# Two stacked tanh recurrences on one core: another order of VectorE's work, and a wait of ScalarE moved

## The diff under test

In the loop over both layers VectorE interleaves them: a layer's sum of half 0 stands ahead of the other layer's difference of half 1, and each layer's sum of half 1 ahead of its own difference of half 0. The difference of layer 1's half 1 is thereby made in the next step, the last one after the loop. Counts at the start are shifted by one for that half. ScalarE waits for GpSimd's use of the states behind the fp16 tanh of half 0 instead of ahead of it. The turns with one layer alone keep their order.

```diff
--- before.py
+++ after.py
@@ -131,6 +131,10 @@
         def steps_done(turn, u):
             return turn * U + (u + 1)
 
+        def states_before(l, h):
+
+            return 1 if (l, h) == (1, 1) else 0
+
         def chunks_done(c):
             return (c + 1) * U
 
@@ -217,7 +221,7 @@
 
             def add_states(c, part):
                 now = PARTS[part]
-                wait_apart(tanh_done[1][-1], steps_done(c + 1, now.stop - 1))
+                wait_apart(tanh_done[1][-1], steps_done(c + 1, now.stop - 1) + states_before(1, 1))
                 wait_apart(h_used[0][part], used(0, c, part))
                 nc.gpsimd.tensor_tensor(chunk(c)[:, :, now, :], chunk(c)[:, :, now, :], h_chunk[1][:, :, now, :],
                                         ALU.add).then_inc(h_used[1][part], U)
@@ -242,7 +246,8 @@
             for h in range(H):
                 pool.sem_inc(z_ready[1][h], U)
                 pool.sem_inc(sum_ready[1][h], U)
-                pool.sem_inc(tanh_done[1][h], U)
+            pool.sem_inc(tanh_done[1][0], U)
+            pool.sem_inc(h_ready[1][1], U)
             pool.wait_ge(x_first_loaded, 16)
             split_x0(0)
 
@@ -255,8 +260,13 @@
             for l in L:
                 pool.wait_ge(h0_hi, l + 1)
                 for h in range(H):
-                    nc.gpsimd.tensor_tensor(h_part[l][0][:, half(h), LO, :], start[:, half(h), :],
-                                            h_part[l][0][:, half(h), HI, :], ALU.subtract).then_inc(h_ready[l][h], l * U + 1)
+                    if (l, h) == (1, 1):
+                        nc.gpsimd.tensor_copy(h_chunk[l][:, half(h), U - 1, :],
+                                              start[:, half(h), :]).then_inc(tanh_done[l][h], U + 1)
+                    else:
+                        nc.gpsimd.tensor_tensor(h_part[l][0][:, half(h), LO, :], start[:, half(h), :],
+                                                h_part[l][0][:, half(h), HI, :],
+                                                ALU.subtract).then_inc(h_ready[l][h], l * U + 1)
 
             turn(0, layer1=False)
             pool.wait_ge(x_rest_loaded, 16)
@@ -281,13 +291,13 @@
 
             def step(l, turn, u):
 
-                for part, now in enumerate(PARTS):
-                    if u == now.start:
-                        act.wait_ge(h_used[l][part], steps_done(turn, u))
                 for h in range(H):
                     act.wait_ge(sum_ready[l][h], steps_done(turn, u))
                     nc.scalar.activation(h_part[l][(u + 1) % 2][:, half(h), HI, :], z_sum[l][:, half(h), :], ACT.Tanh,
                                          scale=1.0 / WSCALE)
+                    for part, now in enumerate(PARTS):
+                        if (h, u) == (0, now.start):
+                            act.wait_ge(h_used[l][part], steps_done(turn, u))
                     nc.scalar.activation(h_chunk[l][:, half(h), u, :], z_sum[l][:, half(h), :], ACT.Tanh,
                                          scale=1.0 / WSCALE).then_inc(tanh_done[l][h], 1)
 
@@ -359,31 +369,44 @@
                 dve.reg_mov(registers[u % 2], steps_done(turn, u))
                 return dve.snap(registers[u % 2])
 
-            def steps(layers, turn, behind=None):
-
-                due = count(turn, 0)
+            def total(l, h, u, now):
+                dve.wait_ge(z_ready[l][h], now)
+                nc.vector.tensor_reduce(z_sum[l][:, half(h), :], z_terms(l, h, u), AX.XY,
+                                        ALU.add).then_inc(sum_ready[l][h], 1)
+
+            def remainder(l, h, u, made):
+                dve.wait_ge(tanh_done[l][h], made)
+                part = h_part[l][(u + 1) % 2]
+                nc.vector.tensor_tensor(part[:, half(h), LO, :], h_chunk[l][:, half(h), u, :],
+                                        part[:, half(h), HI, :], ALU.subtract).then_inc(h_ready[l][h], 1)
+
+            def lone_step(l, turn, u):
+                for h in range(H):
+                    total(l, h, u, steps_done(turn, u))
+                for h in range(H):
+                    remainder(l, h, u, steps_done(turn, u) + states_before(l, h))
+
+            for u in range(U):
+                lone_step(0, 0, u)
+                split_layer1(u)
+
+            with dve.Fori(1, C) as c:
+                due = count(c, 0)
                 for u in range(U):
                     now = due
-                    for l in layers:
-                        for h in range(H):
-                            dve.wait_ge(z_ready[l][h], now)
-                            nc.vector.tensor_reduce(z_sum[l][:, half(h), :], z_terms(l, h, u), AX.XY,
-                                                    ALU.add).then_inc(sum_ready[l][h], 1)
-                        if l == layers[-1] and u + 1 < U:
-                            due = count(turn, u + 1)
-                        made = h_part[l][(u + 1) % 2]
-                        for h in range(H):
-                            dve.wait_ge(tanh_done[l][h], now)
-                            nc.vector.tensor_tensor(made[:, half(h), LO, :], h_chunk[l][:, half(h), u, :],
-                                                    made[:, half(h), HI, :],
-                                                    ALU.subtract).then_inc(h_ready[l][h], 1)
-                    if behind:
-                        behind(u)
-
-            steps((0,), 0, behind=split_layer1)
-            with dve.Fori(1, C) as c:
-                steps(L, c)
-            steps((1,), C)
+                    total(0, 0, u, now)
+                    remainder(1, 1, (u - 1) % U, now)
+                    total(0, 1, u, now)
+                    remainder(0, 0, u, now)
+                    total(1, 0, u, now)
+                    remainder(0, 1, u, now)
+                    total(1, 1, u, now)
+                    if u + 1 < U:
+                        due = count(c, u + 1)
+                    remainder(1, 0, u, now)
+            remainder(1, 1, U - 1, C * U + states_before(1, 1))
+            for u in range(U):
+                lone_step(1, C, u)
 
         @block.tensor
         def _(pe):
```

## The computation

```python
def layer(x, h0, Wx, Wh, b):
    xw = einsum('ntd,dh->nth', x, Wx) + b
    def step(prev_h, xw_t):
        next_h = tanh(prev_h @ Wh + xw_t)
        return next_h, next_h
    return all states of scan(step, h0, xw by time)

x = x + layer(x, cond, L0_Wx, L0_Wh, L0_b)
x = x + layer(x, cond, L1_Wx, L1_Wh, L1_b)
```

## Baseline

| what | value |
|---|---|
| time, median of 3 runs | 3669.18 us (3668.82 to 3669.33) |
| time of the profiled execution | 3667.91 us |
| its span | 3665.8 us |
| granted TensorE clock, mean | 0.997 |
| TensorE matmul busy | 3633.4 us (99%) |
| VectorE busy | 2315.0 us (63%) |
| ScalarE busy | 2035.0 us (56%) |
| GpSimd busy | 704.3 us (19%) |
| step matmuls L414, busy | 3384.0 us, 131072 of 176 ns each |
| idle before L414, ended by DVE h_wide L377 | 14.9 us |
| sums L370, each | 170 ns |
| differences L377, each | 167 ns |
| tanh L289 and L291, each | 198 ns and 190 ns |

### Its profile

One profiled execution on the slowest core, in us unless ns is written; L12 is line 12 of the kernel. 1 busy time (PEld: TensorE's weight loads), 2 busy tenths in 40 slices (PEclk: granted clock), 3 DMA queues, 4 the chain that ended last, 5 costly groups with the idle time before them and its releaser, 6 DMA issues.

```text
span 3665.8 us, 329194 instructions
## 1 busy us (share of the span) xinstructions
PE 3633.4 (99%) x139553; PEld 3621.4 (99%) x139553; DVE 2315.0 (63%) x16424; ACT 2035.0 (56%) x16401; POOL 704.3 (19%) x2958
## 2 busy tenths in 40 slices
PE   7999999999999999999999999999999999999998
PEld 7999999999999999999999999999999999999998
DVE  6666666666666666666666666666666666666665
ACT  5555555555555555555555555555555555555554
POOL 2121112111211121111111121112111211121111
PEclk9999999999999999999999999999999999999998
DMA  3000000000000000000000000000000000000000
GB/s 140 0 0 0 0 0 0 0 0 0 23 0 0 0 0 0 0 0 0 0 23 0 0 0 0 0 0 0 0 0 23 0 0 0 0 11 0 6 3 4
DMA packets 3970, 21.24 MB, mean 6 GB/s; under 512 B 472, under 2 KB 1008, under 8 KB 3312
## 3 DMA queue, kind: packets, MB, share of 16 engines
q1 hardware_dynamic: 3952, 20.99, 1.4%
HBM read 12.60 MB, written 8.39 MB: 6 GB/s over the span
## 4 chain that ended last, share of the span: by engine, by line
PE 98%; ACT 1%; DVE 1%; issue 0%; DMA 0%; SPq 0%; POOL 0%; POOLq 0%; ACTq 0%
PE banks L414 91%; PE banks L399 7%; PE banks L393 1%; ACT h_wide L289 0%; DVE h_wide L377 0%; ACT h_chunk L291 0%; DVE z_sum L370 0%; DMA w_f_h<-wh 0%; DVE w_part_h L334 0%; DVE w_part_x L334 0%; SPq L148 0%; SPq L153 0%; ACT w_part_h L276 0%; DVE b_rest L327 0%; SPq L157 0%
## 5 line engine op out<-in xcount | busy, mean ns | idle before, releaser
L414 PE MATMUL banks<-h_wide,w_part_h 128*128 128x32 f16 x131072 | 3384.0, 176 | 17.8 <-DVE h_wide L377 14.9
L414 PEld LDWEIGHTS banks<-h_wide,w_part_h 128*128 128x128 f16 x131072 | 3365.3, 96 | 26.9 <-DVE h_wide L377 18.1
L289 ACT ACTIVATE h_wide<-z_sum 128x4 f16<-128x4 f32 x8192 | 1624.7, 198 | 1624.1 <-DVE z_sum L370 1623.7
L377 DVE TENSOR_TENSOR h_wide<-h_chunk,h_wide 128x4 f16<-128x4 f32 x8192 | 1364.9, 167 | 1069.6 <-ACT h_chunk L291 944.5
L291 ACT ACTIVATE h_chunk<-z_sum 128x4 f32<-128x4 f32 x8192 | 1554.7, 190 | 0.0
L370 DVE TENSOR_REDUCE z_sum<-banks 128x4 f32<-128x16 f32 x8192 | 1267.9, 170 | 274.4 <-PE banks L414 252.3
L209 POOL TENSOR_TENSOR x_part<-x_next,h_chunk 128x32 f16<-128x32 f32 x512 | 129.4, 253 | 2744.6 <-ACT h_chunk L291 2744.6
L399 PE MATMUL banks<-x_part,w_part_x 128*128 128x64 f16 x8224 | 280.6, 193 | 0.0
L399 PEld LDWEIGHTS banks<-x_part,w_part_x 128*128 128x128 f16 x8224 | 265.4, 98 | 0.0
L222 POOL TENSOR_TENSOR X<-X,h_chunk 128x32 f32 (+1 forms) x512 | 129.1, 252 | 78.1 <-ACT h_chunk L291 25.6
L214 POOL TENSOR_TENSOR x_part<-x_sum,x_part 128x32 f16<-128x32 f32 x512 | 129.3, 253 | 74.0
(11 more groups left out here) (17 smaller groups left out, 10.3 us busy)
## 6 DMA issues: line engine op xcount, KB each, us to landing
X<-x_t SPq DMA_DIRECT2D x1, 8064.0 KB, 27.3
out_t<-X SPq DMA_DIRECT2D x3, 2048.0 KB, 7.5
w_f_x<-wx SPq DMA_DIRECT2D x4, 512.0 KB, 4.5
w_f_h<-wh SPq DMA_DIRECT2D x4, 512.0 KB, 5.7
out_t<-X SPq DMA_DIRECT2D x1, 1024.0 KB, 4.3
out_t<-X SPq DMA_DIRECT2D x1, 512.0 KB, 2.7
out_t<-X SPq DMA_DIRECT2D x1, 256.0 KB, 2.0
X<-x_t SPq DMA_DIRECT2D x1, 128.0 KB, 4.2
```

The lines of the kernel that those rows point to most:

```text
L289: nc.scalar.activation(h_part[l][(u + 1) % 2][:, half(h), HI, :], z_sum[l][:, half(h), :], ACT.Tanh, scale=1.0 / WSCALE)
L377: nc.vector.tensor_tensor(made[:, half(h), LO, :], h_chunk[l][:, half(h), u, :], made[:, half(h), HI, :], ALU.subtract).then_inc(h_ready[l ...
L414: last = nc.tensor.matmul(banks[:, at:at + NW], w_part["h", l][:, k, w, m * P:(m + 1) * P], h_wide[l][odd][:, k, :], start=(hk, m % MH, k, ...
```

## Forecast, written ahead of the run

TensorE was taken as the bound, at 0.79 us a step once unstalled: 118 us saved if all stalls go gives 3551 us; with about a quarter of that kept by the late difference, 3580 us, range 3543 to 3640.

## On the chip

The edit saved 1.7% of the run time.

The changed kernel took 3605.61 us (median of 4 runs, 3604.7 to 3608.41) against 3669.0 us for the kernel before in the same job: ratio 0.9829, 95% interval 0.9812 to 0.9846. It is 63.4 us faster; 89 us had been predicted.

The account below looks back on a forecast made before the run.

Parts of the forecast that it names:

- TensorE's hidden stalls: Two-layer loop: gaps of some 60 ns in weight issue leave TensorE "busy"; 6 weight loads in 0.1 us instead of 8.
- A ring through VectorE's order: Sum, tanh, both differences, other layer's first sum: 0.87 us against TensorE's 0.79; the change leaves a 0.77 us ring.
- ScalarE's moved wait touches one step in four and has slack: ScalarE's wait for GpSimd, moved behind half 0's fp16 tanh: claimed to have slack; no time was put on it.
- The ceiling of 118 us: Gain if all TensorE stalls in the loop go: about 4,064 steps at 0.029 us each, giving 3551 us.
- A quarter of the stalls kept by the late last difference: Last difference comes about 0.17 us later, behind the sum; a stall of 0 to 0.02 us a step may stay.
- The lone steps and the projections unchanged: Outside the two-layer loop: the 32 lone steps and the projections were to stay as they are.

## Review

### Why the prediction was right in direction and range, and 26 us too low

**The main cause.** TensorE, the bound engine, could run a step in 0.800 us. In the old order the work between two steps' sums (sum, tanh, differences of both halves, and then the other layer's sum) formed a ring through VectorE of 0.804 us, with no slack at all. In eight of the 32 steps of a turn the tanh in that ring had two semaphores to wait for, which put an instruction of 61 ns ahead of it and made the ring 0.87 us. The new order takes the next sum ahead of the last difference, so that the ring opens and has some 0.1 us of slack; and the moved wait takes the 61 ns away. The order alone took 3605.92 us and the moved wait alone 3614.84, against 3668.37 before, so they save 62.5 and 53.5 us; both together took 3605.61. The gains overlap, they don't add. With the wait on 20 instead of 8 tanh a turn the old order lost 99.1 us and the new one 2.1.

If each of the eight had cost its full 61 ns, that would be 8 x 0.061 x 127 = 62 us. That this is near the 63.4 of the whole change is chance, for taking just these instructions away gave 53.5. By the lengths of the steps, six of the eight gave back some 57 ns each, and the two at the turn's start only about 52 ns together. The rest of what the new order brings, about 9 us more, is mainly the 4 ns of each ordinary step. The new order moves two sums, the one ahead of the other layer's last difference and a layer's second sum ahead of its own first difference. No run parts the two; that the first of them opens the ring is argued from the timeline.

**TensorE's hidden stalls, read from gaps in the weight loads under 99% busy: right.** The turns went from 26.24 to 25.74 us with no change in the work.

**A ring through VectorE's order, which the change opens: right, but it was priced from the wrong step.** The prediction took 0.87 us for the ring from one stretch of the trace, and 0.77 for the chain of sum, tanh and first difference that would be left. That stretch held a tanh with the extra instruction. Undisturbed the ring took 0.804 us in most steps, and the chain that is left takes 0.70, so it leaves TensorE 0.10 us of slack where the prediction saw 0.02. The sign was there: between the first sum and the tanh lay 0.26 us in some steps and 0.20 in others, and the long steps stood only behind those in which ScalarE waits for GpSimd.

**"ScalarE's moved wait touches one step in four and has slack": right for the kernel after, wrong for the kernel before.** In the new order it cost nothing in either place: with it put back the kernel took 3605.92 us, and with it moved 3605.61. In the old order it had no slack, and moving it alone brought 53.5 us, which the prediction put at nothing. So most of the stalls that it saw were this instruction's, of which it says nothing. That did not spoil the forecast, because opening the ring removes the same stalls; this much was luck.

**The ceiling of 118 us: too high.** It used 24.6 ns a matmul, from a lone step's 32 weight loads in 0.86 us. The sustained pace is 25.0 ns, 0.800 us a step instead of 0.79. The stalls that could go, beyond 25 ns from one matmul start to the next, were 0.628 us in a turn of 1024 step matmuls, 80 us over 127 turns. The Trainium skill gives about 60 cycles, an issue floor of some 25 ns, for the isolated gap of matmuls of up to 64 columns (TensorE: Matmul & The Clock Gate, Back-to-back issue gap). The trace agrees at 32 columns, with 25.0 ns sustained at a granted clock of 1.00; the projections' 64-column matmuls took 0.93/32 = 29 ns each.

**A quarter of the stalls kept by the late last difference: wrong cause, and nearly the right share by luck.** The last difference starts only 0.09 us behind the sum (1525.98 behind 1525.89), not 0.17. That is 0.78 us into the step, its data can be there at 0.99, and TensorE asks for them at 1.10; steps run at 800 ns flat, so it costs nothing. (The kernel finishes half 0 of a step's output after 20 matmuls, 12 and 8, and not after 22 as was said ahead of the prediction. The sum was all the same reckoned well, at 0.69 us into the step: matmul 20 ends at 19 x 0.025 + 0.176 = 0.65, and the sum starts 0.04 behind it.) What stays, 0.153 us a turn or 19 us in all, stands at the start of a turn (897 and 814 ns for steps 1 and 2) and at TensorE's inner loop (826 and 812 ns for steps 15 and 16). So by the matmul starts 80 - 19 = 61 us went, close to the measured 63.4. The 89 us forecast were a ceiling of 118 less a quarter; the ceiling is what made the forecast 26 us too low.

**The lone steps and the projections unchanged: right** to within 3 us: outside the two-layer loop the profiled executions took 72.8 us before and 75.7 after, and those of the other four kernels 73.2 to 75.8.

### What to carry to other kernels

An engine that runs in program order for two interleaved chains should take the next chain's first operation ahead of the last chain's last one whenever that last one isn't due yet: here it cost nothing, and it turned a ring with no slack into one that absorbs small delays. A second semaphore on the first operation of such a ring was a delay even where it was long satisfied, so hang it on a later operation that waits for nothing, if the earlier one doesn't touch what the semaphore guards (here the fp32 states, which the second tanh writes). And price a ring from several turns of it, ordinary ones apart from those with something extra, for the difference between them may be the whole gain.

### What was not expected of the hardware

- A satisfied wait was not free where the instruction had another: 61 ns in the records of ScalarE, 64 ns each by the run with 1548 more of them. The wait that was given the instruction of its own was that for the sum, which comes last, and the tanh kept the one that was long satisfied, so the time of the instruction fell behind the event. Whether it would be free with the two the other way round was not tried.
- A wait that fell on a register instruction of ScalarE cost the ring nothing (half of the waits added in the old order).
- At a turn's start VectorE's difference stretches while GpSimd's fp16 difference runs. In the timeline after, VectorE's takes 0.41 us where 0.16 is usual, and ends at 1520.34, with GpSimd's operation (1520.31):

```profile
1519.85 0.46 POOL L200 TENSOR_TENSOR x_part<-X,x_part 128x128 f16<-128x128 f16 x1 [0.19 <-POOL x_part L198]
...
1519.93 0.41 DVE L380 TENSOR_TENSOR h_wide<-h_chunk,h_wide 128x4 f16<-128x4 f32 x1
```

This late end makes the longest stall that is left (the 897 ns of step 1): the next step of that layer starts 0.06 us behind it. Before the change the same meeting made VectorE's pair of differences 0.53 us long instead of 0.35. GpSimd's fp32 sums beside VectorE (0.25 us each) showed no such stretch, while beside GpSimd's two copies at the turn's start (L198 and L206, 0.29 us each) a difference took 0.21 to 0.22 us. That the one holds up the other is read from the coinciding ends alone; it was not tried.
